# First graph attention: the next unit's scores between block products, and sums stored in three parts

### What is the reference?

```python
def gnn(x, edge, W, a_l, a_r):                    # 6250 nodes, 100000 edges, 4 heads of 64
    h = (x @ W).reshape(N, H, F)
    h_l, h_r = (a_l * h).sum(-1), (a_r * h).sum(-1)
    row, col = edge[0], edge[1]
    e = leaky_relu(h_l[row] + h_r[col], 0.2)
    m = segment_max(e, row)                       # softmax over the edges of one row node
    ex = exp(e - m[row])
    att = ex / maximum(segment_sum(ex, row)[row], 1e-16)
    return segment_sum(att[:, :, None] * h[col], row)
...
x = x + gnn(layernorm(x), stack([src, dst]), W, a_l, a_r)   # the stage that is changed
x = x + ffn(layernorm(x), ...)                    # second graph attention and four experts
```

### What does the change do?

The store of a unit is split in three, one for each block, each with a semaphore of its own; GpSimd waits for the store of block 0 before the first 11 transfers of a refill, for that of block 1 before the next 11, and so on. TensorE turns the scores of a unit before the last block's products of the unit before it, and VectorE builds the one-hot matrices of the last block behind the scores. SyncE brings a slot's tail rows ahead of the last block's store of the unit before. The number of gathers, products, copies and bytes is the same.

```diff
     SUB, NSUB = 11, 3
+    EARLY, LATE = range(0, 2), range(2, 3)
...
-        self.s_stored = [sem(f"stored{z}") for z in range(GROUPS)]
+        self.s_stored = [[sem(f"stored{z}_{b}") for b in range(self.NSUB)] for z in range(GROUPS)]
...
     def gather(self, g, n, z):
-        g.wait_ge(self.s_stored[z], n(16, 16))
+        g.wait_ge(self.s_stored[z][0], n(16, 16))
...
         for k in range(WIDE):
+            if k and k % self.SUB == 0:
+                g.wait_ge(self.s_stored[z][k // self.SUB], n(16, 16))
+                g.sem_inc(self.s_pad_pool, 1)
             g.indirect_dma_start(self.ring[z][:, k, 0:self.TW], None, self.table,
...
-        def unit(r, z, first, more):
-            if not first:
-                sp.wait_ge(self.s_rows[z], r * (16 * WIDE) + 16 * WIDE)
-                sp.wait_ge(self.s_stored[z], r * 16 + 16)
-                sp.dma_start(self.ring[z][LIVE:P, :, 0:TW],
...
-            sp.wait_ge(self.s_out, r * (GROUPS * (pairs_per_unit + 1)) + ((z + 1) * (pairs_per_unit + 1) + 2))
...
-            sp.dma_start(sums[:, bass.ds(r * CHAINS + z * WIDE, WIDE), :], self.ring[z][:, :, :])\
-                .then_inc(self.s_stored[z], 16)
...
+        def bring_tail(r, z):
+            sp.wait_ge(self.s_rows[z], r * (16 * WIDE) + 16 * WIDE)
+            for b in range(blocks):
+                sp.wait_ge(self.s_stored[z][b], r * 16 + 16)
+            sp.dma_start(self.ring[z][LIVE:P, :, 0:TW],
...
+        def store(r, first, z, b):
+
+            sp.wait_ge(self.s_out, r * (GROUPS * per) + ((first * GROUPS + z) * per + 1 + (b + 1) * NP + 2))
+            sp.dma_start(sums[:, bass.ds(r * CHAINS + (first * CHAINS + z * WIDE + b * SUB), SUB), :],
+                         self.ring[z][:, b * SUB:(b + 1) * SUB, :]).then_inc(self.s_stored[z][b], 16)
...
+        def unit(r, z, begun, more):
+            if begun:
+                bring_tail(r, z)
+            if z:
+                finish(r, 0, z - 1, more)
+            elif begun:
+                finish(r, -1, GROUPS - 1, True)
+            for b in range(blocks - 1):
+                store(r, 0, z, b)
...
-    def add_runs(self, pe, n, z):
+    def add_runs(self, pe, n, z, blocks):
...
-        for b in range(self.NSUB):
+        for b in blocks:
...
     def scores(self, v, n, z):
...
+        self.one_hots(v, n, z, self.LATE)
         q.wait()
         q.step(v.tensor_copy(self.held[:, z, :], self.high[:, :, LIVE - 1]))
         v.sem_inc(self.s_drop, 1)
...
+                    def weights(n, z):
+
+                        att.bring_scores(pe, n, z)
+                        if z:
+                            att.add_runs(pe, n, z - 1, att.LATE)
+                        att.turn_weights(pe, n, z)
+
+                    def products(n, z):
+                        att.add_runs(pe, n, z, att.EARLY)
+                        if z == GROUPS - 1:
+                            att.add_runs(pe, n, z, att.LATE)
...
-                            att.turn_scores(pe, n, z)
+                            weights(n, z)
                             for i in shares[2 * z]:
                                 found2.ranks.rows(pe, r * per_round + ahead, r * per_round + ahead, i)
-                            att.add_runs(pe, n, z)
+                            products(n, z)
```

More of the change, by code:

```diff
@@ L1600, in fill @@
         sp.wait_ge(self.s_units, 16 * GROUPS)
-        sp.sem_inc(self.att.s_stored[2], 16)
+        for stored in self.att.s_stored[2]:
+            sp.sem_inc(stored, 16)
     def places(self, g):
@@ L1802, in sync @@
         sp.dma_start(self.sums[x.rows:x.rows + 1, :], self.nothing[:, :]).then_inc(self.s_nothing, 16)
-        pairs_per_unit = self.NSUB * len(self.pairs)
+        SUB, NP, blocks = self.SUB, len(self.pairs), self.NSUB
+        per = blocks * NP + 1
         for z in range(GROUPS):
             sp.dma_start(self.own[z][:, :, :].rearrange("p l h -> p (l h)"), own_units[0, z, :, :]).then_inc(self.s_own[z], 16)
-        def unit(r, z, first, more):
-            if not first:
-                sp.wait_ge(self.s_rows[z], r * (16 * WIDE) + 16 * WIDE)
-                sp.wait_ge(self.s_stored[z], r * 16 + 16)
-                sp.dma_start(self.ring[z][LIVE:P, :, 0:TW],
-                             sums[LIVE - 1:LIVE, bass.ds(r * CHAINS + (z * WIDE - CHAINS), WIDE), 0:TW])\
-                    .then_inc(self.s_tail[z], 16)
-            sp.wait_ge(self.s_out, r * (GROUPS * (pairs_per_unit + 1)) + ((z + 1) * (pairs_per_unit + 1) + 2))
-            if not more:
+        def bring_tail(r, z):
[3 more added lines that the diff above has]
+            sp.dma_start(self.ring[z][LIVE:P, :, 0:TW],
+                         sums[LIVE - 1:LIVE, bass.ds(r * CHAINS + (z * WIDE - CHAINS), WIDE), 0:TW])\
+                .then_inc(self.s_tail[z], 16)
@@ new lines, in store, with finish @@
+        def store(r, first, z, b):
+            sp.wait_ge(self.s_out, r * (GROUPS * per) + ((first * GROUPS + z) * per + 1 + (b + 1) * NP + 2))
+            sp.dma_start(sums[:, bass.ds(r * CHAINS + (first * CHAINS + z * WIDE + b * SUB), SUB), :],
+                         self.ring[z][:, b * SUB:(b + 1) * SUB, :]).then_inc(self.s_stored[z][b], 16)
+        def finish(r, first, z, more):
+            store(r, first, z, blocks - 1)
+            if more:
+                sp.dma_start(self.own[z][:, :, :].rearrange("p l h -> p (l h)"),
+                             own_units[bass.ds(r + (first + 1), 1), z, :, :].rearrange("o i n -> (o i) n"))\
+                    .then_inc(self.s_own[z], 16)
+            else:
@@ L1816, in unit @@
                 sp.dma_start(self.carry[z * WIDE:(z + 1) * WIDE, :],
                              self.ring[z][LIVE - 1:LIVE, :, :]).then_inc(self.s_carry, 16)
-            sp.dma_start(sums[:, bass.ds(r * CHAINS + z * WIDE, WIDE), :], self.ring[z][:, :, :])\
-                .then_inc(self.s_stored[z], 16)
-            if more:
-                sp.dma_start(self.own[z][:, :, :].rearrange("p l h -> p (l h)"), own_units[bass.ds(r + 1, 1), z, :, :]
-                             .rearrange("o i n -> (o i) n")).then_inc(self.s_own[z], 16)
+        def unit(r, z, begun, more):
[7 more added lines that the diff above has]
+                store(r, 0, z, b)
@@ L1824, in sync @@
         for z in range(GROUPS):
-            unit(0, z, True, True)
+            unit(0, z, False, True)
         with sp.Fori(1, K - 1) as r:
             for z in range(GROUPS):
-                unit(r, z, False, True)
+                unit(r, z, True, True)
         for z in range(GROUPS):
-            unit(K - 1, z, False, False)
+            unit(K - 1, z, True, False)
+        finish(K - 1, 0, GROUPS - 1, False)
         for z in range(GROUPS):
-            sp.wait_ge(self.s_stored[z], 16 * (K + 1))
+            for b in range(blocks):
+                sp.wait_ge(self.s_stored[z][b], 16 * (K + 1))
@@ L1838, in begin_tensor, with bring_scores @@
         pe.sem_inc(self.s_sum, self.NSUB * len(self.pairs))
-    def turn_scores(self, pe, n, z):
+    def bring_scores(self, pe, n, z):
         rows, D, ident = self.ring[z], self.D, self.c["ident"]
@@ L1847, in turn_scores, with turn_weights @@
         last.then_inc(self.s_e, 1)
+    def turn_weights(self, pe, n, z):
+        ident = self.c["ident"]
         pe.wait_ge(self.s_exp, n(GROUPS, z + 1))
@@ L1891, in free_slots @@
         for z in range(GROUPS - 1):
-            v.sem_inc(self.s_stored[z], 16)
+            for stored in self.s_stored[z]:
+                v.sem_inc(stored, 16)
     def begin_vector(self, v):
@@ L1904, in begin_vector, with one_hots @@
         v.wait_ge(self.s_iota, 1)
-    def one_hots(self, v, n, z):
+    def one_hots(self, v, n, z, blocks):
         x, SUB, NP, q = self.index, self.SUB, len(self.pairs), self.q
-        for b in range(self.NSUB):
+        for b in blocks:
             v.wait_ge(self.s_sum, n(GROUPS * self.NSUB * NP, (z * self.NSUB + b + 1) * NP))
@@ L2248, in _ @@
                     att.begin_tensor(pe)
+                    def weights(n, z):
[7 more added lines that the diff above has]
+                            att.add_runs(pe, n, z, att.LATE)
                     for z in range(GROUPS):
-                        att.turn_scores(pe, n0, z)
-                        att.add_runs(pe, n0, z)
+                        weights(n0, z)
+                        products(n0, z)
                     with pe.Fori(0, TURNING) as r:
@@ L2254, in _ @@
                         order2.turn_over(pe, r * 2)
-                        att.turn_scores(pe, n, 0)
+                        weights(n, 0)
                         order2.turn_back(pe, r * 2)
-                        att.add_runs(pe, n, 0)
+                        products(n, 0)
                         order2.turn_over(pe, r * 2 + 1)
-                        att.turn_scores(pe, n, 1)
-                        att.add_runs(pe, n, 1)
+                        weights(n, 1)
+                        products(n, 1)
                         order2.turn_back(pe, r * 2 + 1)
```

(14 more changed lines are left out.)

### What does the profiler show before the change?

How to read it: one execution, slowest core, us unless ns; L and a number is a source line. 1 busy time by engine, 2 the same in 40 slices (tenths; PEclk the granted TensorE clock), 3 DMA queues, 4 the chain that set the end, 5 groups by cost and what they waited for, 6 DMA issues and landing times. The chain is left out here.

```text
span 4648.5 us, 25433 instructions
## 1 busy us (share of the span) xinstructions
PE 1906.8 (41%) x7309; PEld 1364.6 (29%) x7316; DVE 1849.9 (40%) x3710; ACT 590.2 (13%) x1135; POOL 1850.6 (40%) x1908
## 2 busy tenths in 40 slices
PE   5214033443443344445542143446464443546720
PEld 4111022222222222223431032334343332435510
DVE  7777456344545363345430111222222122122558
ACT  4100011111111111112320000001010110101000
POOL 0004744444445343541567544443333444433030
PEclk9557566666665666667556576778786776878865
DMA  3111234434334333342631111110101111110415
GB/s 123 16 33 33 75 108 137 140 108 145 135 125 129 135 98 130 110 138 94 202 92 8 18 23 20 28 27 18 34 18 27 15 26 28 27 27 18 149 50 183
DMA packets 196575, 354.56 MB, mean 76 GB/s; under 512 B 55275, under 2 KB 160674, under 8 KB 193074
## 3 DMA queue, kind: packets, MB, share of 16 engines
q0 software_dynamic: 73264, 122.14, 12.1%
q1 hardware_dynamic: 73977, 181.57, 10.7%
q10 hardware_dynamic: 49260, 50.05, 3.2%
HBM read 181.47 MB, written 171.59 MB: 76 GB/s over the span
## 5 line engine op out<-in xcount | busy, mean ns | idle before, releaser
L567 POOL DMA_INDIRECT at_ring<-table,e_col x872 | 830.9, 953 | 1061.8 <-DMA at_sums<-at_ring 799.9
L1795 POOL DMA_INDIRECT at_ring<-table,at_idx x792 | 780.0, 985 | 253.5 <-issue 234.9
L1863 PE MATMUL at_psS<-at_ring,at_hot 128*128 128x260 f32 x1584 | 561.4, 519 | 656.8 <-issue 375.4
L1863 PEld LDWEIGHTS at_psS<-at_ring,at_hot 128*128 128x128 f32 x1584 | 378.0, 256 | 837.7 <-issue 537.9
L809 PE MATMUL pick_rows<-pick_table,late_space 128*128 128x272 bf16 x1368 | 211.6, 313 | 700.1 <-DVE late_space L846 351.3
L1357 PE MATMUL ffn_psH<-xnT,late_space 128*128 x896 | 380.4, 585 | 197.8 <-ACT late_space L1392 189.7
L1368 PE MATMUL ffn_psY<-late_space 128*128 128x256 f32 x1568 | 381.8, 405 | 169.7 <-issue 90.3
L1420 DVE TENSOR_TENSOR late_space<-ffn_psY,ffn_b 128x256 f32<-128x256 f32 x196 | 82.6, 424 | 914.9 <-PE ffn_psY L1368 432.7
L1368 PEld LDWEIGHTS ffn_psY<-late_space 128*128 128x128 f32 x1568 | 318.0, 205 | 231.0 <-issue 99.8
L1885 ACT ACTIVATE at_ring<-at_psS 128x520 f32<-128x520 f32 (+1 forms) x432 | 240.4, 568 | 1028.0 <-remote 477.3
L809 PEld LDWEIGHTS pick_rows<-pick_table,late_space 128*128 128x128 bf16 x1368 | 142.8, 108 | 756.8 <-DVE late_space L846 366.7
(11 more groups left out here) (367 smaller groups left out, 2371.0 us busy)
## 6 DMA issues: line engine op xcount, KB each, us to landing
at_sums<-at_ring SPq DMA_DIRECT2D x24, 4356.0 KB, 12.1
products<-late_space ACTq DMA_DIRECT2D x28, 896.0 KB
late_space<-products SPq DMA_DIRECT2D x16, 896.0 KB, 11.9
at_ring<-table,e_col POOLq DMA_INDIRECT x872
at_ring<-table,at_idx POOLq DMA_INDIRECT x792
at_sums<-at_ring SPq DMA_DIRECT2D x16, 768.0 KB, 3.2
late_space<-products ACTq DMA_DIRECT2D x12, 896.0 KB, 11.0
table<-np_rows SPq DMA_DIRECT2D x7, 910.0 KB, 4.2
```

The lines of the kernel that those rows point to most:

```text
L567: g.indirect_dma_start(self.ring[z][:, k, 0:TW], None, self.table, bass.IndirectOffsetOnAxis(ap=self.runs.col[:, u * U + k:u * U + k + 1], ...
L1795: g.indirect_dma_start(self.ring[z][:, k, 0:self.TW], None, self.table, bass.IndirectOffsetOnAxis(ap=self.idx[:, z, k:k + 1], axis=0)).the ...
L1863: last = pe.matmul(self.psS[at % 2][:, k - lo, 0:TW], self.hot[:, b, k, :], rows[:, b * self.SUB + k, 0:TW], start=True, stop=True)
```

### How fast was the old version?

| what | value |
|---|---|
| time, median of 3 runs | 4660.03 us (4654.28 to 4662.77) |
| the profiled execution: its own time, its span | 4650.18 us, 4648.5 us |
| busy over the span: PE, PEld, DVE, ACT, POOL | 41%, 29%, 40%, 13%, 40% |
| HBM traffic | 181.47 MB read, 171.59 MB written |

### Did it help?

Change in run time: -5.5%.

| | before | after |
|---|---|---|
| time, median of 8 runs each | 4661.4 us (4654.28 to 4667.3) | 4401.05 us (4389.26 to 4419.78) |
| ratio | | 0.9445, 95% interval 0.9426 to 0.9464 |
| span of the profiled execution | 4648.5 us | 4409.4 us |

The kernel is 260 us faster; the two profiled executions differ by 239.1 us. First the page's costliest groups of the changed kernel (xcount, busy us, mean ns, idle before, what ended most of it), which answer to the earlier trace rows, and its row of the stores (KB each, median us from issue to landing).

A forecast was written before the change was run, and what follows sets the result against it. It took the cycle of a slot's refill and the store before it as the bound: 10 us less in 21 refills, perhaps 5 us in each of three last units, against 25 us; net about 200 us, so 4460 us, range 4350 to 4620.

The forecast's parts named there:

- The cycle: In the changed stage, a slot's refill and the store before it: about 43 us of transfers, 28 us idle, about 71 us a unit.
- Bringing the tail rows ahead of the store: Earlier tail, with scores beside the last block, shortens what must follow; 6.64 us of VectorE's wait cited, no separate gain given.
- The size of the pause: GpSimd's wait ahead of a refill: 5 us drain, 8 us copies, 5 us third of the store; 18 us for 28.
- the drain: Part of GpSimd's pause ahead of a refill: some 5 us for transfers to drain.
- Two small terms: Last three units, nothing to refill, gain perhaps 5 us each; against it 25 us for stores against gathers and delaying rank products.
- The term for the refills: GpSimd's wait ahead of refills: 10 us less in each of 21, 210 us.
- The way to the other side: Pause splits in three, each with drain and store, copies advancing little: 31 us a unit, about 4725 us; slower 0.12.

### Why was the prediction right?

The prediction was 4460 us in 4350 to 4620 us, faster; the kernel took 4401.05 us, 260 us less than before. The main cause is GpSimd's wait ahead of each of the 21 refills of the ring, which fell from 28.3 us to 16.8 us (593.3 us in all to 353.0 us) while its transfers kept their 780 us.

- **The cycle was named rightly.** The prediction said that refill and store form the cycle, about 43 us of transfers and 28 us of pause. In the changed kernel the starts of the first and last refill lie 1194.6 us apart where they lay 1419.8 us apart, 225.3 us less over 20 intervals, 11.3 us each. The first refill starts 20.2 us sooner (626.2 for 646.4 us). From the last refill's start to the start of the stage's last copy it now takes 157.4 us in place of 148.9 us, and what comes behind is 2 us shorter: 225.3 + 20.2 - 8.5 + 2.1 = 239.1 us, the whole difference of the two spans.

- **What made the pause shorter.** The change has four parts, and kernels with some of them put back tell them apart. Stores in three parts alone gave 107 us on a kernel of 4636 us: a refill waits for the last piece, and 1452 KB land about 5 us after issue where 4356 KB took 12.1 us. Letting the refill begin behind the first third is worth 118 us: with the refill held until all three parts had landed, the rest of the change kept, the kernel took 4519.3 us. The new order (TensorE turns the next unit's scores ahead of the last block) is worth 52 us: with the old order put back the kernel took 4453.1 us. Most of that falls in the last six refills, where VectorE ranks (435.4 us for 394.1 us from the fifteenth refill to the last): over the first fifteen GpSimd's wait is 14 us in either order, over the last five 16.8 us with the new order and 26.0 us with the old. Without the early start the order is worth only 23 us (4542.7 to 4519.3 us). Bringing the tail rows ahead of the store showed no gain that the runs resolve (ratios to before of 0.9767 without and 0.9752 with it, with overlapping intervals), though the prediction had let it count for something.

- **The size of the pause: close, and partly by luck.** The prediction put 5 us for transfers to drain, 8 us for half a unit's copies and 5 us for a third of the store, 18 us; the mean is 16.8 us. Over the first fifteen refills it is 14.0 us: 4.2 us to the next copy, 4.6 us from there to the store's issue and 5.2 us to its landing. The store was right and the drain nearly so. The copies were mis-sized, 4.6 us for 8, because only block 0's copies must be done ahead of the refill, and two to six of these were left; the prediction had counted all copies that the transfers leave over. What lifts the mean towards 18 us is in none of the three terms: the sixteenth refill, where VectorE goes over to ranking, waits 53.9 us ahead of block 0 (one refill of the kernel before waits 51.6 us there), and 42.6 us are waits inside the last six refills.

- **Two small terms.** The prediction gave the last three units 15 us of gain; from the start of the last refill on the stage took 8.5 us longer, with 64 copies still to come where 54 were: a refill that begins sooner leaves more of the stored unit behind it. It put 25 us on stores beside gathers and on TensorE's products for VectorE's ranking, which now stand ahead of the last block. The stores show no such cost: a third lands in 4.9 us (median) with refills beside it, and in 5.1 to 5.3 us where a refill waits for all of them. What the rank products cost was not measured apart. The term for the refills, 210 us, measured 593.3 - 353.0 = 240 us.

- **The way to the other side hardly came.** It was a pause split in three, each with its own drain and store. Inside refills GpSimd waited only 7 times in 42, 42.6 us in all: while it brings the first third, the second and third are mostly stored. The exceptions are five of the last six refills, where it waited 4.9 to 10.8 us each, 42.0 us together, for the store of the last block, whose products the new order puts behind the next unit's scores. The price of the other side hung on copies that advance little beside transfers, and in the cycles read that is so only from 7 us or more after a refill's start.

- **Why copies come late is still open.** The prediction took the transfers for the cause and did not say what in them. It is neither their volume nor their number of rows: ScalarE's idle time ahead of copies that the profile ends with "remote" is 300.1 us in 53 waits in the changed kernel, 309.5 us in 58 with a quarter of the bytes in each row (4389 us), and 292.5 us in 44 with 16 rows in place of 128 (4429 us, its kernel before 4636 us). Nor is it ScalarE as such: in the kernel with the old order put back it starts the exponents, beside a refill, 0.1 us behind VectorE's last step, while its copy of what TensorE turned starts 10.4 us behind TensorE's end, and 19 of VectorE's 27 ranking steps that wait for TensorE there start over 1 us behind it. What comes late is TensorE's results; why, no run shows. Fewer transfers, or slower ones, were not tried.

### What carries over to other kernels?

Where a buffer's refill waits for its store, read two times from the trace: how long the store takes from issue to landing, and how much work stands between the first part that is done and the last. The first is paid even when nothing overlaps, so a store in parts helps by itself if the last part lands sooner (12.1 us to about 5 us here, 107 of 260 us); the second is what a refill by parts wins, and it counts only what must really be done ahead of the first part. And where results come late in one stretch, a chain of many hand-overs is worth beginning sooner: the scores pass from TensorE to VectorE, ScalarE, TensorE and ScalarE again, and beginning them one block earlier was worth 52 us with the refill by parts, 23 us without.

### What did the runs show of the hardware that was not expected?

While GpSimd issues indirect transfers one behind the other, what TensorE has computed reaches the other engines late. A copy of ScalarE takes 0.60 us; its idle time ahead of copies that ends with "remote" is 466.3 us in 81 waits in the changed stage of the kernel before and 287.6 us in 51 in the changed one, 5.8 and 5.6 us each, up to 11.7 us in the changed one. Below, in the kernel before, the products of the copy at 1563.44 us end at 1555.41 us; VectorE, which waits for no other engine in this stretch, runs its sorting back to back:

```profile
1554.27 1.14 PE L1863 MATMUL at_psS<-at_ring,at_hot 128*128 128x260 f32 x4 [0.17 <-ACT at_ring L1885]
...
1557.74 0.39 ACT L1885 ACTIVATE at_ring<-at_psS 128x260 f32<-128x260 f32 x1 [3.52 <-remote]
...
1558.37 0.69 DVE L182 TENSOR_TENSOR e_code<-e_spare 128x512 f32<-128x512 f32 x1
...
1558.98 0.69 DVE L183 TENSOR_TENSOR e_code<-e_spare 128x512 f32<-128x512 f32 x1
...
1559.70 0.69 DVE L182 TENSOR_TENSOR e_spare<-e_code 128x512 f32<-128x512 f32 x1
...
1563.44 0.60 ACT L1885 ACTIVATE at_ring<-at_psS 128x520 f32<-128x520 f32 x1 [5.31 <-remote]
```

VectorE starts late as well where it needs TensorE's results. In the kernel with the old order put back, 27 of its ranking steps wait for TensorE more than 8 us into a refill, and 19 of them start over 1 us behind the products. Here one starts 3.6 us or more behind, while TensorE goes on 0.05 us behind VectorE:

```profile
1683.87 0.63 PE L376 MATMUL turned<-rank_parts,rank_past 128*128 128x512 bf16 x1
1688.13 0.75 DVE L383 TENSOR_SCALAR_CACHE_REDUCE rank_less<-turned,rank_node 128x512 bf16<-128x512 f32 x1 [4.81 <-remote]
1688.81 0.08 DVE L383 DVE_READ_ACCUMULATOR rank_less<-turned,rank_node  x1
...
1688.94 0.61 PE L375 MATMUL turned<-rank_parts,rank_past 128*128 128x512 bf16 x1 [4.44 <-DVE rank_less L383]
```

So it is hand-overs from TensorE that are late here, though not every one of them, and not those to it. The profile models where a matmul ends, so it can't tell a late product from a late signal. In the cycles read here copies still ran freely 7 to 13 us into a refill; in the kernels before and after, the last copy that came late started at most 5.7 us behind GpSimd's last transfer. The lateness went away neither with a quarter of the bytes nor with an eighth of the rows.

A store of 1452 KB landed in 4.9 us and one of 4356 KB in 12.1 us: three times the bytes, two and a half times the time. The Trainium skill, "DMA: Bandwidth & Descriptors", section "Anatomy of one DMA — SWDGE (gpsimd) path", gives a fit of 2.0 us plus the bytes at 436 GB/s; an estimate from that page is 5.4 and 12.2 us, and the trace agrees, though the page's fit is of transfers issued by GpSimd and these are issued by SyncE.
